# Inverse square roots of four layer normalisations and one degree vector: from GpSimd's power to ScalarE's square root and DVE's reciprocal

**Profile.** One profiled execution on the slowest core, in us unless ns is written; L12 is line 12 of the kernel. 1 busy time (PEld: TensorE's weight loads), 2 busy tenths in 40 slices (PEclk: granted clock), 3 DMA queues, 4 the chain that ended last, 5 costly groups with the idle time before them and its releaser, 6 DMA issues.

```text
span 331.0 us, 4421 instructions; the slowest of 8 cores (329.0 to 331.0 us)
## 1 busy us (share of the span) xinstructions
PE 290.8 (88%) x1638; PEld 166.4 (50%) x1638; DVE 256.2 (77%) x419; ACT 228.5 (69%) x276; POOL 108.6 (33%) x60
## 2 busy tenths in 40 slices
PE   5898999898999899887787877879999959999993
PEld 5354855753443345611111111147544839999993
DVE  2329777857899999999999999956335758797986
ACT  1847886237998885688888888856687516778742
POOL 2698300200000000457798779952910000000000
PEclk9799999999999999999999999999999996999999
DMA  6999300003899200000000000000014000000001
GB/s 189 320 332 342 113 1 2 0 1 140 146 128 128 30 4 0 5 0 0 2 1 0 0 3 0 1 0 2 0 67 190 0 0 2 2 1 2 1 2 63
DMA packets 6730, 18.37 MB, mean 56 GB/s; under 512 B 786, under 2 KB 1202, under 8 KB 6706
## 3 DMA queue, kind: packets, MB, share of 16 engines
q1 hardware_dynamic: 6708, 18.09, 21.0%
HBM read 15.95 MB, written 2.13 MB: 55 GB/s over the span
## 4 chain that ended last, share of the span: by engine, by line
PE 37%; DVE 35%; issue 10%; DMA 6%; ACT 5%; SPq 4%; POOL 2%; DVEq 1%; POOLq 0%
PE U L753 9%; PE U L622 9%; DVE ring L1054 7%; DVE ring L1106 6%; PE U L869 6%; DVE U L1060 6%; DMA adjN<-adj_rows 6%; PE U L818 4%; DVE ring L1196 3%; PE U L824 2%; PE U L865 2%; SPq L341 2%; ACT adjN L587 2%; SPq L339 2%; POOL stat L390 2%
## 5 line engine op out<-in xcount | busy, mean ns | idle before, releaser
L1106 DVE SCALAR_TENSOR_TENSOR ring<-pm,col,U 128x1024 f32<-128x1024 f32 x64 | 77.7, 1276 | 3.6 <-PE U L622 3.6
L525 ACT ACTIVATE ring<-ring 128x1024 f32<-128x1024 f32 x64 | 67.7, 1058 | 14.1 <-DVE ring L1106 7.9
L869 PE MATMUL U<-stacks,ring 128*128 128x129 f32 x512 | 61.2, 284 | 4.2 <-DVE ring L1196 4.2
L869 PEld LDWEIGHTS U<-stacks,ring 128*128 128x128 f32 x512 | 60.7, 200 | 6.4 <-DVE ring L1196 5.4
L404 POOL TENSOR_SCALAR m<-adjT 128x1024 f32<-128x1024 f32 x8 | 29.1, 3632 | 69.7 <-DVE mneg L1070 68.5
L622 PE MATMUL U<-stacks 97*128 97x512 bf16 x128 | 37.5, 384 | 14.7 <-DVE ring L1106 14.0
L452 ACT ACTIVATE ring<-U 128x1024 bf16<-128x1024 f32 x48 | 45.4, 1029 | 6.3 <-DVE mx L1052 3.5
L737 PE MATMUL U<-adjN,misc 128*128 128x512 bf16 x128 | 35.8, 379 | 2.6 <-DVE mx L1060 2.6
L753 PE MATMUL U<-ring,va 128*32 128x512 f32 x256 | 33.9, 604 | 1.5 <-ACT ring L525 1.5
L639 PE MATMUL U<-adjT,hN 128*128 128x512 f32 x64 | 31.9, 623 | 3.4 <-ACT hN L447 3.4
L622 PEld LDWEIGHTS U<-stacks 97*128 97x128 bf16 x128 | 7.3, 97 | 53.1 <-DVE ring L1106 51.1
(11 more groups left out here) (165 smaller groups left out, 394.0 us busy)
## 6 DMA issues: line engine op xcount, KB each, us to landing
adjT<-adj_cols SPq DMA_DIRECT2D x8, 512.0 KB, 10.8
adjN<-adj_rows SPq DMA_DIRECT2D x8, 512.0 KB, 17.8
stacks<-scratch_qk_parts SPq DMA_DIRECT2D x12, 256.0 KB, 12.7
scratch_qk_parts<-misc SPq DMA_DIRECT2D x2, 768.0 KB, 4.8
misc<-scratch_rho SPq DMA_DIRECT2D x3, 512.0 KB, 4.2
late_sb<-late SPq DMA_DIRECT2D x1, 906.0 KB, 19.2
xin<-x_tiles SPq DMA_DIRECT2D x2, 256.0 KB, 3.4
ring<-w_rows SPq DMA_DIRECT2D x1, 512.0 KB, 19.4
```

What stands on the lines that cost most here:

```text
L525: nc.scalar.activation(ring[:, n % RING, :], ring[:, n % RING, :], ACT.Exp).then_inc(weights, 1)
L869: return pe.matmul(acc_of(h, t), ring[:, j, t * P:(t + 1) * P], vals[:, j, h, :], start=(j == 0 and t in (0, 3, 6)), stop=(j == T - 1), sk ...
L1106: ins = V.scalar_tensor_tensor(ring[:, n % RING, :], pm[:, bass.ds(sign[h] + (j % 2) * 2 * N, N)], wabs[:, h:h + 1], u[:, :], ALU.mult, AL ...
```

**Timings so far.**

- time, median of 3 runs: 333.31 us (332.82 to 333.7)
- the profiled execution: its time, its span on the slowest core: 332.75 us, 331.0 us
- spans of the eight cores: 329.0 to 331.0 us, clock 0.982 to 0.992
- busy: TensorE, DVE, ScalarE, GpSimd: 88%, 77%, 69%, 33% of the span
- chain that ended last, by engine: PE 37%, DVE 35%, issue 10%, DMA 6%, ACT 5%, POOL 2%
- all powers of GpSimd (L390, L397): 8 of 1,015 ns mean, 2 of 1,022 ns median

**Computes.**

```python
def _layernorm(x, axis=-1, eps=1e-05):
    m = jnp.mean(x, axis=axis, keepdims=True)
    v = jnp.var(x, axis=axis, keepdims=True)
    return (x - m) / jnp.sqrt(v + eps)

h = jnp.maximum(_layernorm(x), 0.0); x = x + L0(h, adj)   # (1+eps) h + adj h, then a 2-layer MLP
h = jnp.maximum(_layernorm(x), 0.0); x = x + L1(h, adj)   # D^-1/2 (adj + I) D^-1/2 h W^T + b, ReLU
h = jnp.maximum(_layernorm(x), 0.0); x = x + L2(h, adj)   # 8-head attention, edge bias adj, mask adj
h = jnp.maximum(_layernorm(x), 0.0); x = x + L3(h, adj)   # 4-head graph attention mixed with softmax(adj)

# in L1
adj_hat = adj + jnp.eye(n)
deg = jnp.sum(adj_hat, axis=-1)
d_inv_sqrt = jnp.where(deg > 0, deg ** (-0.5), 0.0)
```

**Modification.** The ten powers leave GpSimd. ScalarE takes square roots in place, in its own program order: the first half's ahead of the normalising ReLUs, the second half's behind the first four of them. DVE takes the reciprocals as it makes the coefficients. In normalisation 1 the degrees' roots go ahead of the variances', and that normalisation now stands ahead of the copy of the adjacency maxima.

```diff
-            def norm(k, between=None):
-                for half in range(2):
-                    c = slice(half * HT, half * HT + HT)
-                    pool.wait_ge(ln_var, 2 * k + half + 1)
-                    nc.gpsimd.tensor_tensor(rstd[:, c], ve[:, c], mhalf[:, c], ALU.pow).then_inc(ln_rstd, 1)
-                    if half == 0 and between:
-                        between()
-
-            def degree_power(k):
-                c = slice(k * HT, (k + 1) * HT)
-                pool.wait_ge(deg_ok, k + 1)
-                nc.gpsimd.tensor_tensor(dpos[:, c], degc[:, c], mhalf[:, c], ALU.pow).then_inc(deg_power, 1)
...
-            norm(0)
...
-            degree_power(0)
-            norm(1, between=lambda: degree_power(1))
-            norm(2)
...
-            norm(3)
...
-            def normalise(k, src):
+            def root(k, half, with_degree):
+                c = slice(half * HT, half * HT + HT)
+                if with_degree:
+                    act.wait_ge(deg_ok, half + 1)
+                    nc.scalar.activation(degc[:, c], degc[:, c], ACT.Sqrt).then_inc(deg_power, 1)
+                act.wait_ge(ln_var, 2 * k + half + 1)
+                nc.scalar.activation(ve[:, c], ve[:, c], ACT.Sqrt).then_inc(ln_rstd, 1)
+
+            def normalise(k, src, with_degree=False):
+                root(k, 0, with_degree)
                 for t in range(LN_ACT):
+                    if t == HT:
+                        root(k, 1, with_degree)
                     if t % HT == 0:
                         act.wait_ge(ln_coef, 2 * k + t // HT + 1)
...
+            normalise(1, x, with_degree=True)
             to_sbuf(amT[:, :], "amax")
-            normalise(1, x)
...
                     dve.wait_ge(ln_rstd, 2 * i + k + 1)
+                    own(V.reciprocal(rstd[:, c], ve[:, c]))
                     if with_degree:
                         dve.wait_ge(deg_power, k + 1)
+                        own(V.reciprocal(dpos[:, c], degc[:, c]))
                         own(V.tensor_tensor(dinv[:, c], deg[:, c], dpos[:, c], ALU.mult))
```

**After the run.** About level: a run takes 0.38% more time than it did.

| | before | changed |
|---|---|---|
| time, median of 15 runs each | 333.66 us (332.82 to 334.45) | 334.66 us (334.09 to 335.51) |
| ratio, 95% interval | | 1.0038 (1.0027 to 1.0049), slower by 0.38% |
| the profiled execution: its time, span of the slowest core | 332.75, 331.0 us | 335.51, 333.7 us |
| median of the eight cores' spans | 330.1 us | 331.45 us |

The slowest core is core 7 before and core 4 after, and their first 37 us differ by the arrival of input. So the kernels are compared by steps, each the median of eight cores' own steps.

The account below looks back on a forecast made before the run. The prediction took the relay between engines as the bound, wherever the power ends a wait. Normalisations 1 and 2 sum to about zero, normalisation 3 adds 0.8 us: 333.31 + 0.8 = 334.1 us, range 332.8 to 335.1 us.

Parts of the forecast that it names:

- no change that counts: Whole kernel: forecast time 334.1 us, with chance 0.45 of staying within 0.3%.
- nearly even chances for slower: Whole kernel: chance 0.41 for slower, against 0.45 for within 0.3% and 0.14 for faster.
- Normalisation 3 loses 0.8 us: First half: table load and root follow three exponentials, coefficients come near 228.0 instead of 227.23 us, and TensorE inherits 0.8 us.
- Exponential and square root need different tables: ScalarE: the two functions probably need different function tables, a load taking 1.28 us; with one shared table, 332.9 us.
- In normalisations 1 and 2 the loads fall into idle time: ScalarE at the first two normalisations: table loads should fall where it idles, adding no time.
- Normalisations 1 and 2 cancel: First halves lose about 0.25 and 0.20 us to reciprocals, second halves gain none and some 0.4 us; sum about zero.
- The second half was forecast as even: Normalisation 1, second half: losing the power of about 1 us is offset by root, reciprocal and queueing behind four ReLUs.
- The second half of normalisation 3 and the exponential's reload stay hidden: After normalisation 3's first half: the rest stays behind TensorE's softmax work, the table reload falls into slack; no time added.
- To slower, the strongest way: Start of attention: reload delays first score exponentials and what follows by about 0.7 us, ScalarE having 0.67 us idle; 334.8 us.

**Why the prediction was nearly right, and what it missed.**

The kernel became slower: 333.66 to 334.66 us by the medians, 0.38% by the ratio of the runs (1.0038, interval 1.0027 to 1.0049). The main cause is a load of ScalarE's function table (1.28 us) on the path in normalisation 3: TensorE starts there 0.75 us later. The forecast was 334.1 us, 0.8 us above its start of 333.31, and "no change that counts", with nearly even chances for slower. Point by point:

- **Normalisation 3 loses 0.8 us, because the root needs a table load behind ScalarE's three exponentials.** Right, cause and size. The load of 1.28 us runs from 228.09 us, and TensorE's first transpose comes 0.75 us later after the variance than before, on all cores alike; the steps behind give back 0.17 us of it. With copies in place of all roots, which need no load, the same step is 0.39 us shorter than before (1.84 against 2.23 us), and the kernel took 332.94 us (ratio 0.9982, 0.9965 to 0.9999). With the power put back in this one normalisation it took 333.45 us (ratio 1.0002, 0.9983 to 1.0020).
- **Exponential and square root need different tables.** Right: six loads of 1,283 ns instead of one. The Trainium skill's page "ScalarE: Activation LUTs", section "Table sets: the hidden batching unit", lists the two in different sets, and the trace agrees. That section of the Trainium skill puts a switch at about 2.7 us; here the root started 1.29 us after the load did, and the measurement decides.
- **In normalisations 1 and 2 the loads fall into idle time.** Right: in normalisation 2 the load ends 2.07 us before its root starts, which waits for the variance. The load for the adjacency softmax behind normalisation 1 was paid out of ScalarE's wait for the aggregate, which fell from at least 2.37 us to 0.35 us.
- **Normalisations 1 and 2 cancel: +0.25, and -0.2 of 0.2 lost and 0.4 gained.** About right. Normalisation 1 costs 0.33 us on cores where TensorE waits for the first ReLU: the two reciprocals take 0.43 us, and a gap of 0.13 us in front of them shrinks to 0.03. On cores where TensorE was held by its own transposes it costs about 0.05. (The medians say 0.52, because there was one more core of the second, slower kind; the mean of the eight cores says 0.28.) The second half was forecast as even, which came out by luck: its relay is 0.30 us shorter, but TensorE aggregates eight tiles in a run as long as before (15.7 us) from the first half's start. Normalisation 2 gives 0.37 us back.
- **The second half of normalisation 3 and the exponential's reload stay hidden.** Right: its relay is 0.62 us shorter, but first to second transposes stay at 2.95 us, and the steps behind are 0.08 and 0.09 us shorter, not longer.
- **To slower, the strongest way was the reload delaying the first score exponentials and the ring behind them.** Half right in place and wrong in mechanism. The first exponential did come 0.64 us later, and nothing waited for it: with the load kept there and sixteen semaphore increments that nothing waits for added to DVE's program, the step from the first score to the first attend matmul was 6.64 us, as before. What the forecast left out is the 0.41 us that this step lost otherwise: DVE's longer program moved an 8 KB transfer of its instructions from 5.2 us behind to 0.25 us ahead of the packets of a small DMA, the row of softmax shifts that the second four heads' scores wait for, and that row took 1.85 to 2.14 us to land instead of 1.36.

What failed is thus the sum's assumption that nothing else moves. It had 0.8 us for normalisation 3 (measured 0.75) and zero for normalisations 1 and 2 (0.28 - 0.37 = -0.09 by the means of eight cores), and no term for the row of softmax shifts (0.41). These three give 1.07 us, and the small rest takes 0.19 off; the time grew by 1.0 us (medians) to 1.3 us (0.38% of 333.66). The forecast lies 0.56 us under the measured time, of which 0.35 is its start: 333.31 us from three runs, where fifteen gave 333.66.

Two things stay open. The first variance came 0.31 us later in the changed kernel by the medians (37.02 to 37.33), but the arrival of input scatters by over a microsecond between cores there, and other kernels with the change showed 36.97 to 37.49 us. And the time is that of the slowest core, which in both profiles lost some 1.4 us more in the last stage, for part of which its granted clock was 0.50, the 1.2 GHz level. With the load left in normalisation 3 this met 14 of the 28 cores read in the profiles of four kernels, and without it 2 of 32 in four others. It would fit that putting the power back there brought the ratio from 1.0038 down to 1.0002, which is 1.2 us where the step itself is 0.75; but the intervals are too wide to tell the two apart, and whether the later start causes the lower clock is not shown.

**What to carry to other kernels.**

Before a function goes to ScalarE, list which tables its neighbours in program order need, and look where each switch falls: here a switch while ScalarE idled cost nothing, and one behind a burst of exponentials with a consumer waiting cost 1.14 of its 1.28 us (TensorE's start 2.98 us after the variance, against 1.84 without the load). A relay's two halves are worth different things: what is gained in the half that a long stage's unbroken run hides is not gained. Adding instructions to an engine can also move the transfers that bring programs in, as sixteen on DVE did here, so a short DMA on the path, far from the edit, can change its latency. And before a median over cores is read as one number, look whether the cores fall into two kinds: a step of 0.33 or 0.05 us looked like 0.52 here.

**What the runs showed of the hardware that was not expected.**

- An instruction transfer of 8 KB beside a small DMA of 8 KB that ends a wait raised the latter from 1.36 to between 1.85 and 2.14 us; sixteen instructions more on DVE moved the transfer 8.4 us ahead, as counted from the DMA's packets, and undid that; twenty on GpSimd did not move it.
- A table load starts ahead of the wait of its activation: in normalisation 2 it began 3.36 us before the root, as soon as ScalarE was free.
- On 128x4 values the power took 1.01 to 1.04 us on GpSimd, the root 0.19 to 0.21 us on ScalarE and the reciprocal 0.18 us on DVE. Where the power had been waited for, the pair without a table load made the relay 0.3 to 0.6 us shorter, and with one in front of it 0.75 us longer.
